# Graph-network kernel: sources turned one tile at a time, softmax weights stored by halves, last stores on SyncE, 26 early chunks, three input buffers

### Which function is being tuned?

```python
h = jnp.maximum(_layernorm(x, axis=-1), 0.0)
# L0: two blocks; in each
h = relu(graph_norm(x))                       # statistics over all nodes
xl, xr, ee = (h @ Wl), (h @ Wr), (ea @ We)
f = leaky_relu(xl[src] + xr[dst] + ee)        # rows gathered by source and by destination
logits = einsum('ehc,hc->eh', f, att)
m = segment_max(logits, dst);  a = exp(logits - m[dst])
alpha = a / segment_sum(a, dst)[dst]
x = segment_sum(xl[src] * alpha, dst).mean(heads) + bias
# L1: edge MLP on [x[src], edge_attr], segment mean by dst, node MLP on [x, mean]
return x + L1(...)
```

### What was edited?

Program one gathers 26 chunks of sources early and has three buffers for x by channels. In logits 1 the gathered source tiles are turned singly (four transposes to 64 partitions, one ScalarE operation), not in pairs (two transposes to 128 partitions, two ScalarE operations). The softmax divides and stores its weights in two halves, each with its own semaphore; the values stage no longer stands behind a meeting of the engines but waits for the half that it loads, and has rings of five buffers, not six, since the softmax's buffers now live beside it. In values 1 TensorE unites before it founds. In `node_out` SyncE issues the stores and then the next load; GpSimd only adds the bias.

```diff
-EARLY = 20
+EARLY = 26
...
-    XRING, RING, MIDS, TURNS = 2, 3, 3, 5
+    XRING, RING, MIDS, TURNS = 3, 3, 3, 5
...
-                    for j in range(CT // 2):
-                        two = G[i % AHEAD][:, 2 * j:2 * j + 2, :].rearrange("p t c -> p (t c)")
-                        last = nc.tensor.transpose(turn_bank[k][:, j * P:(j + 1) * P], two, m["ident"][:, :])
+                    for j in range(CT):
+                        last = nc.tensor.transpose(turn_bank[k][0:C, j * P:(j + 1) * P], G[i % AHEAD][:, j, :], m["ident"][:, :])
...
-                to = chunk(i, slice(0, C)).rearrange("c (j t p) -> c t j p", j=CT // 2, t=2)
-                for t in range(2):
-                    r = slice(t * C, (t + 1) * C)
-                    last = nc.scalar.activation(to[:, t], turn_bank[i % 2][r, 0:CT // 2 * P].rearrange("c (j p) -> c j p", p=P),
-                                                ACT.Relu, bias=AB[r, 1:2], scale=AB[r, 0:1])
-                last.then_inc(sourced, 1)
+                nc.scalar.activation(chunk(i, slice(0, C)), turn_bank[i % 2][0:C, :], ACT.Relu, bias=AB[0:C, 1:2],
+                                     scale=AB[0:C, 0:1]).then_inc(sourced, 1)
...
-                    gat_softmax(nc, block, held, m, 1)
-                    meet(nc, held, "softmax1", block.sync, block.tensor, block.scalar, block.vector, block.gpsimd)
+                    rows.close()
+                    gat_softmax(nc, block, held, m, 1, w)
                     gat_values(nc, block, held, m, 1, m["DY"])
...
-            step(nc.vector.reciprocal(flat(T), flat(T)))
-            nc.vector.tensor_tensor(flat(L), flat(L), flat(T), ALU.mult).then_inc(done, 1)
+        for g in range(RG):
+            whole, edge = [t[:, g, :, :].rearrange("t h p -> t (h p)") for t in (T, L)]
+            step(nc.vector.reciprocal(whole, whole))
+            nc.vector.tensor_tensor(edge, edge, whole, ALU.mult).then_inc(done, 1)
...
+        for g in range(RG):
+            act.wait_ge(done, g + 1)
+            act.dma_start(m["alpha_row"][:, g * RT * WR:(g + 1) * RT * WR].rearrange("h (t p) -> t h p", p=WR), L[:, g, :, :]
+                          ).then_inc(written[g], 16)
...
-    RING = 6
+    RING = 5
...
+                for g in range(RG):
+                    if c == g * RT * WR // CH:
+                        sp.wait_ge(m["written"][g], 16)
...
+                unite(c)
                 if not onward:
                     found(c)
-                unite(c)
...
+        @block.sync
+        def _(sp):
+            for s in range(STEPS):
+                p, t = shape(s)
+                sp.wait_ge(used, s + 1)
+                sp.dma_start(rows_of(out_table, s), Y[s % RING][0:p, 0:t, :]).then_inc(stored[s % RING], 16)
+                if s + TAIL_RING < STEPS:
+                    n, (p, t) = STEPS + s + TAIL_RING, shape(s + TAIL_RING)
+                    sp.dma_start(X[n % TAIL_RING][0:p, 0:t, :], rows_of(m["XA"], s + TAIL_RING)).then_inc(loaded[n % TAIL_RING], 16)
...
-            for s in range(TAIL_RING - 1):
+            for s in range(STEPS):
                 bias(s)
-            for s in range(STEPS):
-                p, t = shape(s)
-                if s + TAIL_RING - 1 < STEPS:
-                    bias(s + TAIL_RING - 1)
-                pool.wait_ge(out, units(s)[-1] + 1)
-                pool.dma_start(rows_of(out_table, s), Y[s % RING][0:p, 0:t, :]).then_inc(stored[s % RING], 16)
```

More of the change, by code:

```diff
@@ L144, in build @@
                 early = ExitStack()
-                all_met, = sems(held, nc, "softmax0", "met")
+                freed, = sems(held, nc, "early", "freed")
                 gn0 = norm_begin(nc, block, early, m, "gn0", a["gn_weight"][0:1, :], a["gn_bias"][0:1, :], a["gn_mean_scale"][0:1, :])
@@ L155, in build, with _ @@
                 meet(nc, held, "logits0", block.sync, block.tensor, block.scalar, block.vector)
[L156 to L164, removed]
+                with ExitStack() as w:
+                    gat_softmax(nc, block, held, m, 0, w)
+                    @block.gpsimd
+                    def _(pool):
+                        pool.wait_ge(m["met"], 4)
+                        early.close()
+                        pool.sem_inc(freed, 1)
+                    for engine in (block.sync, block.tensor, block.scalar, block.vector):
+                        @engine
+                        def _(eng):
+                            eng.wait_ge(freed, 1)
+                    gat_values(nc, block, held, m, 0, m["T"][1])
                 meet(nc, held, "values0", block.sync, block.tensor, block.scalar, block.vector, block.gpsimd)
@@ L167, in build @@
                 with ExitStack() as w:
-                    gather_sources(nc, block, held, m, w)
+                    rows = w.enter_context(ExitStack())
+                    gather_sources(nc, block, held, m, rows)
                     gn1 = norm_begin(nc, block, held, m, "gn1", a["gn_weight"][1:2, :], a["gn_bias"][1:2, :],
@@ L1201, in _, with gat_softmax @@
                 set_apart(i)
-def gat_softmax(nc, block, held, m, b):
+def gat_softmax(nc, block, held, m, b, ctx):
     stage = f"sm{b}"
[L1212 to L1250, removed]
-            for g in range(RG):
[L1252 to L1294, removed]
-            over_destination(1, L, m["cF"], m["cB"], m["wF"], m["wB"], True, ALU.mult, ALU.add, m["inF"], m["inB"])
-            step(nc.vector.tensor_tensor(flat(T), flat(T), flat(S), ALU.add))
-            step(nc.vector.reciprocal(flat(T), flat(T)))
-            nc.vector.tensor_tensor(flat(L), flat(L), flat(T), ALU.mult).then_inc(done, 1)
@@ new lines, in rows @@
+    def rows(name):
+        return ctx.enter_context(nc.sbuf_tensor(f"{stage}_{name}", [RT, RG, H, WR], F32))
+    L, S, U, F, B, T, X = [rows(n) for n in ("edge", "self", "both", "forward", "backward", "whole", "carried")]
+    SF = ctx.enter_context(nc.sbuf_tensor(f"{stage}_tiles_forward", [H, ROWS + 1], F32))
+    SB = ctx.enter_context(nc.sbuf_tensor(f"{stage}_tiles_backward", [H, ROWS + 1], F32))
+    loaded, ends, carries, shifted, powers, done, taken, dv = sems(
+        held, nc, stage, "loaded", "ends", "carries", "shifted", "powers", "done", "taken", "dve_chain")
@@ new lines, in gat_softmax, with _ @@
+    m["written"] = written = pair(held, nc, stage, "written")
+    banks, ident = m["bank"], m["ident"]
+    flat = lambda t: t[:, :, :, :].rearrange("t g h p -> t (g h p)")
+    @block.tensor
+    def _(pe):
+        for n in range(2):
+            pe.wait_ge(ends, 2 * n + 1)
+            for g in range(RG):
+                nc.tensor.transpose(banks[4][0:H, g * RT:(g + 1) * RT], F[:, g, :, WR - 1], ident[0:RT, 0:RT])
+                last = nc.tensor.transpose(banks[5][0:H, g * RT:(g + 1) * RT], B[:, g, :, 0], ident[0:RT, 0:RT])
+            last.then_inc(carries, 1)
+            pe.wait_ge(ends, 2 * n + 2)
+            for g in range(RG):
+                nc.tensor.transpose(banks[6][0:RT, g * H:(g + 1) * H], SF[:, g * RT:(g + 1) * RT], ident[0:H, 0:H])
+                last = nc.tensor.transpose(banks[7][0:RT, g * H:(g + 1) * H], SB[:, g * RT + 1:(g + 1) * RT + 1], ident[0:H, 0:H])
+            last.then_inc(carries, 1)
@@ new lines, in _ @@
+    @block.scalar
+    def _(act):
+        for n, to in enumerate((L, U, X)):
+            for g in range(RG):
+                act.dma_start(to[:, g, :, :], m["logits_row"][n, :, g * RT * WR:(g + 1) * RT * WR]
+                              .rearrange("h (t p) -> t h p", p=WR)).then_inc(loaded, 16)
+        act.wait_ge(shifted, 1)
+        nc.scalar.activation(flat(S), flat(T), ACT.Exp, scale=-1.0).then_inc(powers, 1)
+        act.wait_ge(shifted, 2)
+        nc.scalar.activation(flat(L), flat(L), ACT.Exp).then_inc(powers, 1)
+        for g in range(RG):
+            act.wait_ge(done, g + 1)
+            act.dma_start(m["alpha_row"][:, g * RT * WR:(g + 1) * RT * WR].rearrange("h (t p) -> t h p", p=WR), L[:, g, :, :]
+                          ).then_inc(written[g], 16)
+        for g in range(RG):
+            act.wait_ge(written[g], 16)
@@ new lines, in _, with over_destination @@
+    @block.vector
+    def _(dve):
+        step = in_order(dve, dv)
+        passes = [0]
+        def over_destination(n, x, forward, backward, tiles_forward, tiles_backward, inside, op0, op1, mask0, mask1):
+            step(nc.vector.tensor_tensor_scan(flat(F), flat(forward), flat(x), 0.0, op0, op1))
+            nc.vector.tensor_tensor_scan(flat(B)[:, ::-1], flat(backward)[:, ::-1], flat(x)[:, ::-1],
+                                         0.0, op0, op1).then_inc(ends, 1)
+            dve.wait_ge(ends, 2 * n + 1)
+            step(nc.vector.tensor_tensor(flat(T), flat(F), flat(B), op1))
+            if inside:
+                step(nc.vector.tensor_tensor(flat(T), flat(T), flat(x), ALU.subtract))
+            dve.wait_ge(carries, 2 * n + 1)
+            step(nc.vector.tensor_tensor_scan(SF[:, 1:ROWS + 1], tiles_forward[:, :], banks[4][0:H, 0:ROWS], 0.0, op0, op1))
```

(47 more changed lines are left out.)

### Where does the old version spend its time?

How to read it: one execution, slowest core, us unless ns; L and a number is a source line. 1 busy time by engine, 2 the same in 40 slices (tenths; PEclk the granted TensorE clock), 3 DMA queues, 4 the chain that set the end, 5 groups by cost and what they waited for, 6 DMA issues and landing times. The chain is left out here.

```text
span 2275.7 us, 26247 instructions
## 1 busy us (share of the span) xinstructions
PE 1586.9 (70%) x7277; PEld 900.4 (40%) x7277; DVE 1458.4 (64%) x2372; ACT 835.9 (37%) x1447; POOL 1477.0 (65%) x1422
## 2 busy tenths in 40 slices
PE   6629969896399892788854988817767666763545
PEld 6617723332144331222212443304444465652445
DVE  6775678885677673556546655517767666571763
ACT  5403367875000002888840000004545443431034
POOL 7667777771077776777701777757777387777046
PEclk9859989999599995999986999858988887875677
DMA  7936634442265541333313756446766355421967
GB/s 246 281 96 214 236 97 127 123 123 73 77 182 171 155 118 39 93 105 98 102 42 108 217 182 187 124 143 210 251 194 228 122 189 219 146 95 42 380 235 289
DMA packets 195816, 361.79 MB, mean 159 GB/s; under 512 B 59230, under 2 KB 114917, under 8 KB 195553
## 3 DMA queue, kind: packets, MB, share of 16 engines
q1 hardware_dynamic: 131904, 297.99, 38.3%
q0 software_dynamic: 45808, 52.09, 9.1%
q10 hardware_dynamic: 17968, 10.13, 1.5%
HBM read 240.37 MB, written 125.07 MB: 161 GB/s over the span
## 5 line engine op out<-in xcount | busy, mean ns | idle before, releaser
L1502 POOL DMA_INDIRECT table_dy<-gv_out,sidx x196 | 190.5, 972 | 157.3 <-DVE gv_out L1434 99.3
L1502 POOL DMA_INDIRECT table_x<-gv_out,sidx x196 | 190.5, 972 | 157.0 <-ACT gv_out L1484 97.7
L1502 POOL DMA_INDIRECT table_mean<-en_out,sidx x196 | 224.6, 1146 | 89.8 <-issue 57.6
L1763 POOL DMA_INDIRECT en_changes<-table_dy,gidx x196 | 218.0, 1112 | 76.6 <-issue 59.7
L875 POOL DMA_INDIRECT gs_rows<-table_x,gidx x196 | 200.4, 1022 | 70.1 <-issue 59.7
L413 POOL DMA_INDIRECT edge_channels<-in_x,gidx x196 | 200.6, 1024 | 66.8 <-issue 59.3
L413 POOL DMA_INDIRECT edge_channels<-table_x,gidx x196 | 187.5, 956 | 67.9 <-issue 59.5
L1369 PE MATMUL bank<-gv_weighted,wout 128*64 128x512 f32 x392 | 201.6, 639 | 27.6 <-DVE gv_weighted L1410 27.4
L1685 ACT ACTIVATE en_node_hidden<-bank,AB 128x384 f32<-128x384 f32 x66 | 43.9, 665 | 444.0 <-PE bank L1655 442.9
L1004 PE MATMUL bank<-gl_difference,wedge 80*128 80x512 f32 x392 | 196.4, 624 | 0.0
L996 PE MATMUL bank<-gl_destination,wself 64*128 64x512 f32 x196 | 114.2, 664 | 80.0 <-DVE gl_self L1139 73.9
(11 more groups left out here) (289 smaller groups left out, 3897.9 us busy)
## 6 DMA issues: line engine op xcount, KB each, us to landing
gv_alpha<-alpha_row SPq DMA_DIRECT2D x392, 128.0 KB
h_channels<-in_xT SPq DMA_DIRECT2D x13, 960.0 KB, 7.7
table_x<-h_centred SPq DMA_DIRECT2D x13, 960.0 KB, 4.7
gb_rows<-table_x SPq DMA_DIRECT2D x13, 960.0 KB, 4.6
table_x<-gb_next SPq DMA_DIRECT2D x13, 960.0 KB
en_node_sum<-in_x SPq DMA_DIRECT2D x13, 960.0 KB
en_node_change<-table_dy SPq DMA_DIRECT2D x13, 960.0 KB
en_node_first<-table_x SPq DMA_DIRECT2D x13, 960.0 KB
```

The source lines that it names most:

```text
L1502: pool.indirect_dma_start(table[:, :], bass.IndirectOffsetOnAxis(ap=m["sidx"][:, t:t + 1], axis=0), OE[k][:, j, :], None, bounds_check=N - ...
L1763: pool.indirect_dma_start(G[p % RING][:, j, :], None, m["DY"][:, :], bass.IndirectOffsetOnAxis(ap=m["gidx"][:, t, 0:1], axis=0)).then_inc( ...
```

### How long did it take before?

| what | value |
|---|---|
| profiled execution | 2277.61 us, span 2275.7 us, granted TensorE clock 0.845 |
| PE / VectorE / ScalarE / GpSimd busy | 1586.9 / 1458.4 / 835.9 / 1477.0 us |
| program one | to about 132 us; its last table store is issued at 125 us |
| logits 0, softmax 0, values 0 | from about 314, 550 and 610 us |
| logits 1, softmax 1, values 1 | from about 895, 1180 and 1229 us |
| logits 1: last gather of a source tile issued; last turn of a source chunk | 1143.22 us; 1157.24 us |
| TensorE's turns of the last chunk in logits 0 | 538.39 us; GpSimd issues its last gather for them at 525.24 us |
| `node_out`, 2200 to 2250 us | DMA share 0.83, 302 GB/s |
| last stores issued | 2264.1 us |

### What was expected?

Program one was taken as bound by GpSimd's issuing as much as by the dense norm, logits 1 by GpSimd's pace. Terms 25 - 9 - 9 - 7 = 0 gave about 2290 us, no change that matters; range 2275 to 2303 us.

### Faster or slower?

The edit hardly moved the run time (+0.25%).

The changed kernel takes 2291.7 us (median of 12 runs, 2280.84 to 2296.24) against 2282.26 us before (12 runs, 2279.32 to 2290.12). The ratio is 1.0025, with a 95% interval of 1.0013 to 1.0037: 5.7 us slower (3.0 to 8.4 us), within the stated range.

What follows compares the result with a forecast made beforehand.

Steps and rivals of the forecast that it cites:

- The early gathers delay everything: Program one: twenty-four more gathers take some 31 us, GpSimd reaches the barrier at about 156 us, everything behind starts later: +25 us.
- The gathers were not missed later: Logits 0: nothing is given back, since the last chunk's turn already comes 13 us after its last gather was issued.
- Three buffers of x don't matter with 26 chunks: Program one: three buffers may speed the dense norm, but it no longer sets the end; no gain counted.
- Turning the sources of logits 1 singly, 9 us: Logits 1: one ScalarE operation of about 0.7 us replaces two of 0.56; at most some 10 us can be had: -9.
- Two softmaxes by halves, 9 us, kept by the values stages: Each softmax: first loads of weights come 4.5 us sooner, twice, kept because GpSimd's scatters pace the values stages: -9 us.
- The last stage, 7 us: Last stage: second store no longer waits for a load (5.5 us) and bias addition (4.3 us); DMA 0.83 busy: -7 us.
- with the gains in logits 1 and in the last stage gone: Strongest slower case: logits 1 stays on GpSimd's pace, the last stage on DMA's, both gains vanish: about 2303 us.

### Why was the prediction right in its time and wrong in some of its terms?

The main cause of the measured outcome is the six chunks more that GpSimd gathers in program one. With that edit alone the kernel took 33.8 us more (ratio 1.0148, 1.0125 to 1.0172); with all the other edits and 20 chunks it took 29.0 us less (0.9873, 0.9851 to 0.9894). The two add up to 4.8 us, and the whole change measured 5.7 us slower (1.0025, 1.0013 to 1.0037), with a median of 2291.7 us. Forecast were 2290 us, 1.5 us over the time then given for before. That these 2290 us and the median agree to 1.7 us is luck in part: twelve runs put the kernel before at 2282.26 us, 6.2 us under the three runs from which the forecast was counted.

- **The early gathers delay everything: right, and the term was too small.** It was put at 25 us and measured 33.8 alone (28.5 to 39.3); in the traces program two starts 29.0 us later in that kernel and 31.8 us later in the whole change, and the trace of that kernel ends 31 us later. The gathers were sized well (31 us; in the traces the last one moved by 27.1 us in that kernel and by 29.8 us in the whole change). What failed was the boundary. The prediction counted from the old start at 132.9 us, took the norm and GpSimd as bounding program one alike, and had program two begin about 2 us behind the last new gather. But the distance from the end of the last gather's record to the next program's first gather was 8.5 us before and 10.4 us with 26 chunks. GpSimd's drain ends 6.6 to 8.5 us behind that record, and GpSimd was already last with 20 chunks (131.0 us, SyncE 127.2). So each of the six chunks cost its whole 5 to 6 us (33.8 / 6): 20 was already past the point where GpSimd held the others, by 3.8 us.
- **The gathers were not missed later: right.** With the early gathers alone the delay is still 29.9 us at the start of logits 0's edge work and 30.1 us at the first scatter of values 1. GpSimd finishes the gathers for logits 0 at 525 us, as before, and TensorE turns the last of them 46 us later, not 13: it never waited for the six chunks. The 13 us that were given as the reason were weak evidence alone, since almost the same distance, 14 us, was read in logits 1 as a stage on GpSimd's pace.
- **Three buffers of x don't matter with 26 chunks: right.** With that edit alone the norm's side is done 5.1 us sooner and waits 7 us for GpSimd. Alone it measured 3.7 us faster (0.5 to 6.9); in the whole change SyncE waits 43 us.
- **Turning the sources of logits 1 singly, 9 us: right.** Alone it measured 11 us (6.9 to 15.1). ScalarE's share fell from 2 x 0.56 to 0.775 us a chunk and the last turn drew up to the last gather, from 14.2 to 7.5 us behind it in the whole change. GpSimd's gathers themselves take 257.1 us there, not 260.4, and hardly wait for TensorE before or after (1.2 us in a window of 180 us), so most of what is left of the stage is their pace. The cap wasn't reached with this edit alone (10.8 us behind).
- **Two softmaxes by halves, 9 us, kept by the values stages: half wrong.** Alone the edit measured 6.4 us (3.4 to 9.4). The first load of weights does come 5 us sooner. The first values stage keeps most of it: from the softmax's first reciprocal to the last scatter it takes 275.0 to 276.6 us in the three kernels with this edit, and 279.5 to 280.0 us in the five without it. The second keeps nothing that shows: 278.1 to 280.7 us with it, 278.5 to 279.9 us without. The step that failed is that both stages keep the earlier start. With this edit alone, the first two chunks of the second stage wait 2.9 and 2.3 us for a small product that TensorE now makes behind the large one, where neither waited before, and 3.6 of 4.1 us are gone by the first scatter. A reordering that looked neutral lies on the path of the stage's first chunk. In the whole change only 1.4 of 4.5 us are gone by then, and 2.2 us go during the scatters, for a reason that no run shows. Five load buffers in place of six went with the edit in both stages and weren't tried alone; the first stage keeps its gain with them.
- **The last stage, 7 us: right, if low.** Alone it measured 11 us (6.9 to 15.1); in the traces the stage's output additions shrink from 62.5 to 54.9 us (54.6 alone). The mechanism was the named one, the second store behind a load and a bias addition: with GpSimd storing it came 10.3 us behind the first, with SyncE 3.35 us. DMA's limit was further off than a busy share of 0.83 at 302 GB/s suggested: after, the stage moved 346 GB/s at a share of 0.85.

The parts add up. Alone: 33.8 - 11.0 - 6.4 - 11.0 = 5.4 us, and the whole measured 5.7. Each part is known to 3 to 5 us only, so an agreement to 0.3 us says less than it seems. The three buffers' 3.7 us are left out there, since with 26 chunks the norm waits anyway. The forecast of 0 came close because two errors met: the cost was 4 to 9 us too small (29.0 us in the trace, 33.8 measured, 25 forecast), and the gains together (28.4 us, forecast 25) a little too small as well.

One sum of the prediction is off: with the gains in logits 1 and in the last stage gone, its own terms leave 25 - 9 = 16 us, some 2304.5 us, and not 2303. Neither gain vanished, so nothing hangs on it.

### What carries over to other kernels?

When engines meet at the end of a program, an engine that only issues DMAs can be the one that holds them. Look at the drains of that line, see who leaves last and by how much, and count the tail behind its last record. Work moved ahead of such a meeting is paid in full unless the engine leaves before the others, and it pays back only where a later stage waited for it; both can be read before the edit. When an edit forces a new order on the next stage, follow that stage's first chunk through it.

### What did the runs show of the hardware that was not expected?

- The wait from GpSimd's last gather in program one to its first in program two was 8.5 us (8.47 or 8.48) in the five other traces with 20 chunks as well as before, whether the last table store was issued at 126.7 or at 119.6 us, and 10.4 us in both kernels with 26 chunks. Why it is longer there isn't known.
- Gathers issued while the norm ends and behind it come 1.25 us apart: from 115.72 to 153.25 us in the kernel after there is not one long one. Beside the norm about one in seven takes 1.8 to 2.9 us, so the average there, short waits for landed gathers included, is 1.5 us. What makes them long isn't shown.
- Stores of 960 KB took longer to land through SyncE than through GpSimd (median 9.1 against 5.4 us), and the stage was still shorter, as they were issued sooner. The Trainium skill ("DMA: Bandwidth & Descriptors", "SWDGE vs HWDGE vs iDMA") calls the hardware path's setup faster. The landing times here don't show that, with loads and stores crowding; the issue fits it, 0.34 us on SyncE's queue against 0.55 us on GpSimd.
